# The second layer's weights read in place by TensorE through a register address

### What does this kernel compute?

```python
def _L0_ffn_ref(x, Wg, W1, b1, W2, b2):
    B, S, D, F, E, K = (2, 256, 128, 512, 8, 2)
    ...                                   # top-2 routing: idx, pos, keep, w for each token
    xe = xe.at[idx1, pos1].add(xt * keep1[:, None])
    xe = xe.at[idx2, pos2].add(xt * keep2[:, None])
    h = jax.nn.gelu(jnp.einsum('ecd,edf->ecf', xe, W1) + b1[:, None, :], approximate=False)
    ye = jnp.einsum('ecf,efd->ecd', h, W2) + b2[:, None, :]
    out = ye[idx1, pos1] * (w1 * keep1)[:, None] + ye[idx2, pos2] * (w2 * keep2)[:, None]
```

### What was edited?

TensorE loads the tile's expert number into a register of its own ahead of the second layer, and its matmuls read W2 in `w2_flat` (the flat view of `w2_sb`) at an address from that register. VectorE's copy and the semaphore `s_w2` that told of it are no longer used.

```diff
             def second_layer(j):
-                pe.wait_ge(s_w2, j + 1)
+                e = pe.value_load(tile_expert[0:1, j:j + 1], min_val=0, max_val=E - 1)
                 if j == 0:
                     pe.wait_ge(s_npre, UNITS)
                 else:
...
                             last = pe.matmul(bank_out[:, i * D:(i + 1) * D], hidden[j % 2][:, c, P * i:P * i + P],
-                                             w2_now[j % 2][:, c * D:(c + 1) * D], start=(i == 0 and c == 0),
+                                             w2_flat[:, bass.ds(e * F + c * D, D)], start=(i == 0 and c == 0),
...
-            def copy_w2(j):
-                if j < 2:
-                    dve.wait_ge(s_h, UNITS - LANES + 1 + j)
-                else:
-                    dve.wait_ge(s_yp, j - 1)
-                dve.tensor_copy(w2_now[j % 2][:, :], w2_flat[:, bass.ds(expert[j] * F, F)]).then_inc(s_w2, 1)
-
...
                 split_w1(j + 1)
-                copy_w2(j)
                 destinations(j)
...
                 if j + 1 < end:
-                    copy_w2(j + 1)
                     destinations(j + 1)
```

### What did one profiled run look like?

One profiled execution on the slowest core, in us unless ns is written; L12 is line 12 of the kernel. 1 busy time (PEld: TensorE's weight loads), 2 busy tenths in 40 slices (PEclk: granted clock), 3 DMA queues, 4 the chain that ended last, 5 costly groups with the idle time before them and its releaser, 6 DMA issues.

```text
span 446.2 us, 8791 instructions
## 1 busy us (share of the span) xinstructions
PE 377.3 (85%) x2624; PEld 334.8 (75%) x2624; DVE 345.8 (77%) x1151; ACT 262.8 (59%) x721; POOL 280.3 (63%) x301
## 2 busy tenths in 40 slices
PE   2869989999999988989997748896799999998960
PEld 1548777878888877778886638885699899998960
DVE  5676887678889888888878996885477776789755
ACT  3647767767677886777876315441457555553520
POOL 4733567874734547777884888777777465545560
PEclk9999999999999998999999965999699999999995
DMA  8999968600000000000000013221322222652624
GB/s 238 318 355 358 348 253 270 238 1 0 2 2 0 2 0 25 19 19 24 30 27 0 30 36 102 74 59 55 113 85 84 66 79 88 181 149 61 187 80 141
DMA packets 43487, 46.88 MB, mean 105 GB/s; under 512 B 5270, under 2 KB 30873, under 8 KB 43440
## 3 DMA queue, kind: packets, MB, share of 16 engines
q1 hardware_dynamic: 30576, 20.98, 16.8%
q10 hardware_dynamic: 8320, 16.91, 10.5%
q0 software_dynamic: 4544, 8.44, 5.7%
HBM read 18.87 MB, written 28.34 MB: 106 GB/s over the span
## 4 chain that ended last, share of the span: by engine, by line
PE 59%; DVE 19%; POOL 9%; issue 7%; DMA 4%; ACT 1%; SPq 1%; DVEq 0%; POOLq 0%
PE bank_xn L656 13%; POOL expert_in L1541 5%; PE lane_bank L468 5%; PE lane_bank L521 4%; PE lane_bank L541 3%; PE bank_hn L627 2%; PE bank_z L641 2%; PE bank_r L641 2%; PE bank_r L642 2%; PE bank_r L643 2%; PE bank_z L642 2%; PE bank_z L643 2%; DVE stats L1010 2%; PE bank_r L473 2%; PE lane_bank L512 2%
## 5 line engine op out<-in xcount | busy, mean ns | idle before, releaser
L1617 POOL DMA_INDIRECT expert_rows<-results,dest x62 | 62.8, 1013 | 44.0 <-DVE results L1303 30.6
L656 PE MATMUL bank_xn<-hn,tz_all 128*128 128x128 f32 x624 | 77.0, 277 | 7.1 <-issue 7.0
L656 PEld LDWEIGHTS bank_xn<-hn,tz_all 128*128 128x128 f32 x624 | 72.7, 192 | 9.6 <-issue 9.5
L1541 POOL DMA_INDIRECT expert_in<-pay,slot_u x64 | 66.3, 1036 | 19.4 <-issue 19.2
L885 ACT ACTIVATE tz_all<-bank_r,b_now 128x256 f32<-128x256 f32 x78 | 32.7, 470 | 58.8 <-PE bank_r L643 58.6
L468 PE MATMUL lane_bank<-ident,work 128*128 128x128 f32 x240 | 37.2, 283 | 22.2 <-DVE work L1039 9.1
L468 PEld LDWEIGHTS lane_bank<-ident,work 128*128 128x128 f32 x240 | 27.7, 143 | 30.5 <-issue 12.1
L1562 POOL TENSOR_TENSOR prob<-prob,zinv 128x512 f32<-128x512 f32 x12 | 15.8, 1314 | 37.9 <-DVE zinv L1089 37.9
L844 ACT ACTIVATE prob<-lane_bank,peak 128x128 f32<-128x128 f32 x96 | 33.8, 372 | 3.8 <-DVE peak L1085 3.8
L1520 POOL TENSOR_TENSOR rms<-rms,neg_half 128x4 f32<-128x4 f32 x24 | 24.9, 1038 | 14.7 <-DVE rms L1073 13.8
L1081 DVE TENSOR_TENSOR work<-lane_bank,rms 128x512 f32<-128x512 f32 x24 | 16.6, 691 | 21.8 <-PE lane_bank L521 15.7
(11 more groups left out here) (234 smaller groups left out, 1232.8 us busy)
## 6 DMA issues: line engine op xcount, KB each, us to landing
expert_in<-blank ACTq DMA_DIRECT2D x8, 2064.0 KB, 9.3
rows<-expert_in SPq DMA_DIRECT2D x39, 129.0 KB, 2.2
x<-in_x SPq DMA_DIRECT2D x8, 256.0 KB, 9.3
c_in<-in_ctx SPq DMA_DIRECT2D x8, 256.0 KB, 8.8
w_sb<-in_W SPq DMA_DIRECT2D x1, 2048.0 KB, 9.5
v<-expert_rows SPq DMA_DIRECT2D x8, 256.0 KB, 3.2
c_in<-expert_rows SPq DMA_DIRECT2D x8, 256.0 KB, 3.6
out<-x SPq DMA_DIRECT2D x8, 256.0 KB
```

What stands on the lines that cost most here:

```text
L656: last = pe.matmul(bank_out[:, i * D:(i + 1) * D], hidden[j % 2][:, c, P * i:P * i + P], w2_now[j % 2][:, c * D:(c + 1) * D], start=(i == ...
L1541: pool.indirect_dma_start(xe_dram, bass.IndirectOffsetOnAxis(ap=slot_u[g][:, i:i + 1], axis=0), pay[l][c][:, b, :], None, bounds_check=las ...
L1617: pool.indirect_dma_start(y_dram, bass.IndirectOffsetOnAxis(ap=dest_of(j)[:, i:i + 1], axis=0), results_of(j)[:, i, :], None, bounds_check ...
```

### What were the times without the change?

| | before |
|---|---|
| median of 3 runs | 445.77 us (445.48 to 446.48) |
| profiled execution, its own time | 447.92 us |
| its span | 446.2 us |
| TensorE matmuls, busy | 377.3 us (85%) |
| VectorE, busy | 345.8 us (77%) |
| share of the chain that ended last | PE 59%, DVE 19%, POOL 9%, issue 7% |
| idle of PE before the second layer's matmuls (L656), whole span | 7.1 us |

### Did it help?

Change in run time: -0.44%.

| | before | after |
|---|---|---|
| median of 18 runs each, side by side | 446.17 us | 444.17 us |
| ratio | | 0.9956 (95% interval 0.9938 to 0.9974) |
| profiled execution's span | 446.2 us | 443.4 us |

What follows compares the result with a forecast made beforehand. The prediction took TensorE to bound the steady tiles and VectorE only some 8 tiles. From 445.8 us, 7 us lost to the exposed load and 3 us gained from the removed copy gave about 449.8 us, range 441.5 to 462.

Steps and rivals of the forecast that it cites:

- TensorE bounds the steady tiles, and the copy there is worth nothing: Steady tile loop: TensorE never idles, period 3.44 us, VectorE waits 0.63 us, so removing the 0.56 us copy gains nothing.
- The price of one load, taken from VectorE: Expert-number load on TensorE's sequencer: costs as on VectorE, 303 ns plus 190 ns register arithmetic, half a microsecond, 39 times.
- one small operation for each of the eight matmuls: Second layer: each of the eight matmuls with a register address wants a further small register operation on TensorE.
- Half of the load exposed, 0.25 us in each of 28 tiles that TensorE bounds, 7 us: TensorE-bound tiles: between all hidden and 0.5 us lost per tile (14 us), half taken: 0.25 us on 28 tiles, 7 us lost.
- Eight tiles, in which VectorE comes last, at about 0.35 us, 3 us gained: Four combining tiles, early-phase and planning tiles: VectorE bounds the loop, so the missing copy gains about 0.35 us each, some 3 us.
- The way named for the other side: TensorE's sequencer leads by over half a microsecond, load vanishes, end near 442.8 us; chance of faster by over 0.2%: 0.36.

### Why was the prediction wrong?

**The main cause of the outcome.** VectorE no longer makes the copy in five late tiles in which it, and not TensorE, comes last, at 0.34 to 0.39 us each, and TensorE's new register load costs its array nothing in the steady tiles. The whole kernel went from 446.17 to 444.17 us, and the late phase of its trace (31 of the 39 tiles) from 107.75 to 106.01 us; of that the five tiles got 1.78 us shorter, and the other tiles together stayed as they were to 0.04 us. With the copy put back in all 39 tiles the gain was gone (447.43 us, ratio 1.0007 to the kernel before); with the copy left out in only those five tiles the median was the changed kernel's (445.25 and 445.23 us side by side), though the late phase of that trace took 106.96 us.

**TensorE bounds the steady tiles, and the copy there is worth nothing: right.** The period stayed 3.44 us, and VectorE's wait for TensorE grew from 0.63 to 1.05 us.

**The price of one load, taken from VectorE: right.** It is 301 ns for the load and 151 ns of arithmetic on TensorE, 303 and 190 ns on VectorE. The register addresses were expected to want one small operation for each of the eight matmuls; they took four of 46 ns in a tile.

**Half of the load exposed, 0.25 us in each of 28 tiles that TensorE bounds, 7 us: this step failed.** With this term the forecast was 449.8 us and slower; the kernel got faster. The step took VectorE's idle time of 0.36 us as a measure for TensorE, and saw only two transposes and the end of the first layer between the load and the second layer. That idle time comes because VectorE's queue there holds nothing: its sequencer waits for TensorE's result, then does the evacuation, then the load. TensorE's sequencer is never in that place in the steady tiles. It runs the load at 359.0 us for a second layer that starts at 360.93 us, with all twelve first-layer matmuls and two transposes still to be done by the array (the first of them starts at 359.19 us); it is done at about 359.65 us, and then still waits for VectorE to evacuate the tile before, until 360.00 us. The first register operation for a matmul follows at 360.0 us, and the array reaches the second layer 0.9 us after that. Twelve steady tiles take 41.39 us, 41.40 us without any load and register address, 41.37 us in the kernel before. So this term is 0 and not 7 us. The Trainium skill, in "TensorE: Matmul & The Clock Gate" (Architectural detail: the array is 16× 32×32, not 1× 128×128), gives TensorE's engine queue a depth of 64 and VectorE's 8. That agrees with a lead of 1.9 us on TensorE; no run here measures the depths.

**Why it could have been seen.** In the trace before, the result that the second layer waits for was ready at 361.41 us (VectorE's evacuation started at 360.99 us), while the array began that second layer at 362.33 us with no idle time:

```profile
360.99 0.42 DVE L1303 TENSOR_TENSOR results<-bank_xn,b_all 128x256 f32<-128x256 f32 x1 [0.62 <-PE bank_xn L656]
```

A sequencer that is held by that wait and still keeps the array full has 0.9 us in hand after it, and whatever stands ahead of the wait has more.

**The lead is finite: shown.** With four loads in front of each second layer the kernel took 472.42 us; a steady tile took 4.28 us instead of 3.44 us, with the array idle 0.6 us each time. The Trainium skill, in "Advanced Engine Details and Errata" (Sequencer Loop), says that engine instructions are pushed into a queue, where they wait for semaphores and resources, and that a control instruction starts executing in the sequencer's microcode. The trace of the changed kernel agrees: its load ran at 359.0 us with fourteen matmuls still ahead of the array. With four loads, 0.65 us apart, the fourth was over only 0.3 us before the second layer began.

**Eight tiles, in which VectorE comes last, at about 0.35 us, 3 us gained: right in kind and in the price, too many tiles.** The four tiles in which VectorE also combines finished token groups gave 0.34 to 0.39 us each (4.36 to 4.02 us a tile for three of them), and the tile in which VectorE weighs the pairs 0.37 us (4.58 to 4.21 us): five tiles, 1.8 us. In the early phase the eight tiles did get shorter (from the first second layer to the eighth 30.47 us before, 29.21 us after), but the chain of waits of the kernel before runs from 288 to 307 us through GpSimd's scatters, about 1.28 us each, and so the shorter tiles are not seen to move the late phase; that is read from the chain of one trace, and no run tested it by itself. In the planning part a copy can cost up to about 1 us in one tile (with 34 copies TensorE waited 1.07 us there, with all 39 put back 1.03 us, in the kernel before only 0.31 us), but between the kernels before and after the four tiles around it went from 14.83 to 14.62 us only: the changed kernel's VectorE waited 0.90 us for a scatter to land right after.

**The way named for the other side came true in its mechanism.** It was a lead of TensorE's sequencer of more than half a microsecond and an end near 442.8 us, 3 us below the kernel before. The lead is 1.9 us and the gain 2.0 us (444.17 against 446.17 us); three tiles counted too many, at 0.35 us each, make up the difference.

**What stays open.** Without load and register address the kernel took 443.15 us, ratio 0.9908 (0.9873 to 0.9942), which is 0.5% under the changed kernel's 0.9956 with overlapping intervals. Of this the late phase shows 0.47 us (105.54 against 106.01 us), about 0.3 us of it in three tiles in which VectorE comes last: there the second layer begins 0.14 us after VectorE's evacuation with the register address and 0.05 us without it (0.10 us in the kernel before). So load and address are free in the steady tiles, but not quite everywhere. Whether the load costs anything before the late phase, where the starts of one and the same program differ by 0.9 us (321.2 and 322.1 us), the runs don't settle. With the copy put back in the five tiles alone 0.85 us were lost by the medians (445.92 us), 1.9 us by the late phase of the trace; with it in all tiles, all of the gain. So the medians leave open whether the five tiles are all of it; in the late phases of the traces before and after they are.

### What carries over to other kernels?

The price of an instruction that only an engine's sequencer executes is to be held against how far that sequencer is ahead of its engine at that place, not against the engine's period: look when the last semaphore in front of the next work was given, and when that work began with no idle time between; the difference is free time. Don't take another engine's idle time as the measure: it may stand behind a wait there. And count a removed piece of work only in the tiles where its engine comes last and no third engine does.

### What did the runs show of the hardware?

- A register load from SBUF took 301 ns on TensorE's sequencer, one block with its arithmetic and assertion 0.65 us from start to start when four stood in a row, and the register operations for the addresses of a second layer 46 ns each, four of them for eight matmuls. The 16 passes of a second layer took 1.95 us in steady tiles with a register address and without one. Right after an idle stretch they took 2.05 us with it, and 2.05 us without it too (2.02 us in the kernel before).
- Where TensorE waited for VectorE's evacuation, its second layer began 0.14 us after the end of it with a register address, 0.05 us with a fixed address and no load.
- VectorE's casts and copies of 128 x 512 of an expert's weights took 0.41 to 0.54 us, except when they started 0.25 to 0.45 us before the end of one of GpSimd's scatters: then they took 0.50 to 0.69 us and ended 0.25 or 0.26 us after the scatter did, in 94 of 96 such cases in the eight traces (0.83 us in the other two). In one planning stretch a cast took 0.69 us instead of 0.43 us and a copy 0.58 us instead of 0.42 us in this way. No run moved the scatters to test it.
- Two executions of the same changed program began the late phase's first second layer at 321.2 and 322.1 us, so a difference of one microsecond between two traces can arise without any edit.
